# Block scales of both quantizers written in full width, turned, and applied behind the transposes; bias rows in other banks

**Profiler page.** How to read it: one execution, slowest core, us unless ns; L and a number is a source line. 1 busy time by engine, 2 the same in 40 slices (tenths; PEclk the granted TensorE clock), 3 DMA queues, 4 the chain that set the end, 5 groups by cost and what they waited for, 6 DMA issues and landing times.

```text
span 89.6 us, 1774 instructions; the slowest of 8 cores (88.8 to 89.6 us)
## 1 busy us (share of the span) xinstructions
PE 76.1 (85%) x636; PEld 63.0 (70%) x636; DVE 64.9 (72%) x148; ACT 51.4 (57%) x115; POOL 52.5 (59%) x72
## 2 busy tenths in 40 slices
PE   2999999999989779394999997999799987992940
PEld 2998887656857567273789995977599974791730
DVE  2473479599993999694999999993379670799421
ACT  0922176858789459989999878777320223222320
POOL 6179990000999996999999999900014780113050
PEclk9999999999999999999999999999999999999999
DMA  1986000001554635000000000000000000000001
GB/s 28 179 235 181 3 0 0 7 7 48 176 91 162 217 93 162 4 0 0 4 7 0 0 0 0 0 0 0 7 0 0 0 0 7 0 4 0 0 1 57
DMA packets 3805, 3.76 MB, mean 42 GB/s; under 512 B 506, under 2 KB 2772, under 8 KB 3796
## 3 DMA queue, kind: packets, MB, share of 16 engines
q1 hardware_dynamic: 3236, 3.17, 12.7%
q10 hardware_dynamic: 560, 0.48, 2.7%
HBM read 3.50 MB, written 0.15 MB: 41 GB/s over the span
## 4 chain that ended last, share of the span: by engine, by line
PE 55%; DVE 19%; ACT 13%; issue 8%; POOL 2%; POOLq 1%; DVEq 0%; ACTq 0%
PE bank L507 29%; PE bank L591 7%; DVE hs L869 4%; ACT bank L424 4%; ACT hc L432 3%; PE bank L604 2%; PE bank L550 2%; PE bank L541 2%; ACT E L416 2%; PE bank L533 2%; PE bank L703 1%; DVE st L892 1%; DVE E L218 1%; PE bank L709 1%; PE bank L527 1%
## 5 line engine op out<-in xcount | busy, mean ns | idle before, releaser
L507 PE MATMUL bank<-ident 128*128 128x128 f32 x206 | 29.7, 296 | 5.2 <-ACT hc L432 3.5
L507 PEld LDWEIGHTS bank<-ident 128*128 128x128 f32 x206 | 25.6, 153 | 8.7 <-ACT hc L432 5.0
L869 DVE TENSOR_TENSOR_SCAN hs<-bank,h0T,dB 128x256 f32<-128x256 f32 x32 | 21.8, 732 | 0.6 <-ACT bank L424 0.5
L320 POOL TENSOR_TENSOR dB<-du,Bbc 128x512 f32<-128x512 f32 x16 | 20.2, 1273 | 0.0
L424 ACT ACTIVATE bank<-delta,negA 128x256 f32<-128x256 f32 x32 | 14.0, 478 | 4.3 <-DVE hs L869 4.3
L218 POOL TENSOR_TENSOR E<-E,duT 128x512 f32<-128x512 f32 x8 | 10.2, 1272 | 0.8 <-ACT E L416 0.7
L507 PE MATMUL bank<-ident,hs 128*128 128x128 f32 x64 | 9.8, 275 | 0.6 <-DVE hs L869 0.6
L416 ACT ACTIVATE E<-bank 128x512 f32<-128x512 f32 x16 | 9.0, 597 | 2.1 <-PE bank L591 2.1
L432 ACT ACTIVATE hc<-bank,Ct 128x256 f32<-128x256 f32 x21 | 8.8, 471 | 1.1 <-PE bank L507 1.1
L507 PE MATMUL bank<-ident,hc 128*128 128x128 f32 x64 | 9.3, 273 | 0.0
L591 PE MATMUL bank<-diagA,rest 64*128 64x256 f32 x64 | 8.7, 399 | 0.3 <-ACT E L416 0.3
(11 more groups left out here) (154 smaller groups left out, 115.3 us busy)
## 6 DMA issues: line engine op xcount, KB each, us to landing
Bbc<-b_rows SPq DMA_DIRECT2D x7, 256.0 KB, 3.5
head<-in_head ACTq DMA_DIRECT2D x1, 320.0 KB, 5.0
Bbc<-b_rows SPq DMA_DIRECT2D x2, 128.0 KB, 3.5
wraw<-in_w_down SPq DMA_DIRECT2D x1, 176.0 KB, 4.6
xs<-in_x SPq DMA_DIRECT2D x1, 128.0 KB, 2.5
xs<-in_x ACTq DMA_DIRECT2D x1, 128.0 KB, 3.3
wraw<-in_w_gate SPq DMA_DIRECT2D x1, 128.0 KB, 4.2
wraw<-in_w_up SPq DMA_DIRECT2D x1, 128.0 KB, 3.9
```

What stands on the lines that cost most here:

```text
L320: nc.gpsimd.tensor_tensor(dB[:, state % HR], du1[:, :, :], row, ALU.mult).then_inc(S["dB_ready"], 1)
L507: return nc.tensor.matmul(out, src, ident[0:m, 0:m], start=start, stop=stop, is_transpose=True)
L869: nc.vector.tensor_tensor_scan(hs[:, state % HSR, dt], bank[DECAY[state % 2]][:, dt * W:(dt + 1) * W], dB[:, state % HR, dt], h0T[:, q, dt ...
```

**Timings so far.**

| | us |
|---|---|
| three runs: median (lowest to highest) | 92.94 (91.24 to 93.06) |
| the profiled execution's own time | 91.42 |
| its span, slowest core (all cores) | 89.6 (88.8 to 89.6) |
| PE busy | 76.1, 85% of the span |
| DVE busy | 64.9, 72% |
| POOL busy | 52.5, 59% |
| ACT busy | 51.4, 57% |

**Computes.**

```python
def fp4_quant_dequant(x):
    shape = x.shape
    xb = x.reshape(shape[:-1] + (shape[-1] // BLOCK, BLOCK))
    scale = jnp.max(jnp.abs(xb), axis=-1, keepdims=True) / 6.0
    scale = jnp.maximum(scale, jnp.float32(1e-12))
    xn = xb / scale
    idx = jnp.searchsorted(_MID, jnp.abs(xn))
    q = _GRID[idx] * jnp.sign(xn) * scale
    return q.reshape(shape)
...
    gate = fp4_linear(x, w_gate)
    y = fp4_linear(x, w_up)
    h = jax.nn.silu(gate) * y
    return fp4_linear(h, w_down)
...
x = x + _layernorm(_L0_attn_ref(_layernorm(x, axis=-1), ...), axis=-1)
x = x + _layernorm(_L0_ffn_ref(_layernorm(x, axis=-1), ...), axis=-1)
```

**Modification.** The scales `sc` and `sc2` are written by GpSimd at the full width of the values. TensorE turns them, ScalarE copies them to SBUF, and VectorE multiplies the turned values by the turned scales as it takes them out of PSUM. The multiplications ahead of the transposes and ScalarE's copies of the turned values go. The lift of quantizer 1 goes to PSUM. Both tiles' transposes of quantizer 2 now stand ahead of both down products. The bias matmuls move from steps 14 and 15 to 12 and 14, one of them to bank 1; state 13 is gathered before state 15 is turned. The warming transposes are counted anew. The bodies of `turned_strip` and `gathered` are those of the loop before, unchanged.

```diff
-WARM = {"hfqT": 70, "hqT": 32}
+WARM = (56, 12, 4, 14, 14)
...
-            "wM": 1, "oT": 2, "oc": 2, "w0": 3, "w1": 3, "w2": 2, ("sb", 0): 2, ("sb", 1): 3,
-            "hfqT": 1, ("g", 0): 2, ("up", 0): 5, ("g", 1): 6, ("up", 1): 7,
+            "wM": 1, "oT": 2, "oc": 2, "w0": 3, "w1": 3, "w2": 2, ("sb", 0): 1, ("sb", 1): 3,
+            "hfqT": 3, "scT": 4, "lift": 5, ("sc2T", 0): 4, ("sc2T", 1): 1, ("g", 0): 2, ("up", 0): 5, ("g", 1): 6, ("up", 1): 7,
...
-        hlift, ht, hfT = (sb(n, [P, C, DM]) for n in ("hlift", "ht", "hfT"))
+        ht, hfT = (sb(n, [P, C, DM]) for n in ("ht", "hfT"))
-        hqT = sb("hqT", [P, C, NF, P])
+        hqT, sc2T = sb("hqT", [P, C, NF, P]), sb("sc2T", [P, C, NF, P])
+        scT = sb("scT", [P, C * DM])
-        amax, recip, sc = sb("amax", [P, C, LB]), sb("recip", [P, C, LB]), sb("sc", [P, C, LB])
-        amax2, recip2, sc2 = sb("amax2", [P, C, HB]), sb("recip2", [P, C, HB]), sb("sc2", [P, C, HB])
+        amax, recip, sc = sb("amax", [P, C, LB]), sb("recip", [P, C, LB]), sb("sc", [P, C, DM])
+        amax2, recip2, sc2 = sb("amax2", [P, C, HB]), sb("recip2", [P, C, HB]), sb("sc2", [P, C, F])
...
             pool.wait_ge(S["am_ready"], 1)
             for j in range(C):
                 pool.wait_ge(S["rs4"], j + 1)
-                nc.gpsimd.tensor_scalar(sc[:, j], amax[:, j], rs345[:, j, 1, 0:1], LEAST, ALU.mult,
+                nc.gpsimd.tensor_scalar(blocks(sc[:, j]), spread(amax[:, j]), rs345[:, j, 1, 0:1], LEAST, ALU.mult,
                                         ALU.max).then_inc(S["sc_ready"], 1)
             for j in range(C):
                 pool.wait_ge(S["rs3"], j + 1)
...
                 nc.gpsimd.tensor_scalar(x1[:, j], z1[:, j], shift[:, j:j + 1], None, ALU.subtract).then_inc(S["x1_ready"], 1)
             for j in range(C):
                 pool.wait_ge(S["am2_ready"], j + 1)
-                nc.gpsimd.tensor_scalar(sc2[:, j], amax2[:, j], 1.0 / 6.0, LEAST, ALU.mult, ALU.max).then_inc(S["sc2_ready"], 1)
-            pool.wait_ge(S["low2_ready"], 1)
-            pool.wait_ge(S["sc2_ready"], 1)
-            nc.gpsimd.tensor_tensor(blocks(hht[:, 0]), blocks(hht[:, 0]), spread(sc2[:, 0]), ALU.mult).then_inc(S["hq_ready"], 1)
+                nc.gpsimd.tensor_scalar(blocks(sc2[:, j]), spread(amax2[:, j]), 1.0 / 6.0, LEAST, ALU.mult, ALU.max).then_inc(S["sc2_ready"], 1)
             for j in range(C):
                 pool.wait_ge(S["var5"], j + 1)
                 nc.gpsimd.tensor_tensor(rs345[:, j, 2, 0:1], var5[:, j:j + 1], halves[:, 2:3],
...
                                      scale=-1.0).then_inc(S["zc_ready"], 1)
             for j in range(C):
                 act.wait_ge(S["xn_ready"], j + 1)
-                nc.scalar.activation(hlift[:, j], hx[:, j], ACT.Abs, scale=MAGIC).then_inc(S["hfM_ready"], 1)
-            act.wait_ge(S["hfqT_ready"], 1)
-            nc.scalar.activation(flat(hfT), bank[BANK["hfqT"]][:, 0:C * DM], ACT.Copy).then_inc(S["hfT_ready"], 1)
+                nc.scalar.activation(bank[BANK["lift"]][:, tile(j)], hx[:, j], ACT.Abs, scale=MAGIC).then_inc(S["hfM_ready"], 1)
+            act.wait_ge(S["scT_ready"], 1)
+            nc.scalar.activation(scT[:, :], bank[BANK["scT"]][:, 0:C * DM], ACT.Copy).then_inc(S["scT_read"], 1)
             for j in range(C):
                 act.wait_ge(S["g_ready"], j + 1)
                 nc.scalar.activation(gth[:, j], bank[BANK["g", j]][:, 0:F], ACT.Silu).then_inc(S["th_ready"], 1)
             for j in range(C):
                 act.wait_ge(S["xn2_ready"], j + 1)
                 nc.scalar.activation(bank[BANK["g", j]][:, 0:F], hhx[:, j], ACT.Abs, scale=MAGIC).then_inc(S["hhM_ready"], 1)
-            for j in range(C):
-                act.wait_ge(S["hqT_ready"], j + 1)
-                nc.scalar.activation(flat(hqT[:, j, 0:NF - 1]), bank[BANK["hqT", j]][:, 0:(NF - 1) * P],
-                                     ACT.Copy).then_inc(S["hqT_act"], 1)
+                act.wait_ge(S["sc2T_ready"], j + 1)
+                f, m = FT[-1]
+                nc.scalar.activation(flat(sc2T[:, j, 0:NF - 1]), bank[BANK["sc2T", j]][:, 0:f], ACT.Copy)
+                nc.scalar.activation(sc2T[0:m, j, NF - 1], bank[BANK["sc2T", j]][0:m, f:f + P],
+                                     ACT.Copy).then_inc(S["sc2T_read"], 1)
             for j in range(C):
                 act.wait_ge(S["down_ready"], j + 1)
                 nc.scalar.activation(squares[:, j], bank[BANK["down", j]][:, 0:DM + 1], ACT.Square, scale=DM ** -0.5,
...
 ...
+            def turned_strip(state):
...
+            def gathered(state):
...
             for s in range(1, NS + 3):
+                ahead = s >= 3 and s == NS
+                if ahead:
+                    gathered(s - 3)
+                    turned_strip(s - 1)
+                if s >= 3 and not ahead:
+                    gathered(s - 3)
...
                         last = nc.tensor.matmul(bank[BANK["w2"]][0:m, i * DM:(i + 1) * DM], wt[:, 2 * NF * DM + f:2 * NF * DM + f + m],
                                                 centre[:, :], start=True, stop=True)
                     last.then_inc(S["wT_ready"], 1)
-                if s in (14, 15):
-                    j = 15 - s
+                if s in (12, 14):
+                    j = (12, 14).index(s)
                     pe.wait_ge(S["row_in"], 16)
-                    pe.wait_ge(S["wT_read"], 2 if j == 1 else 4)
+                    if j == 0:
+                        pe.wait_ge(S["start_ready"], NS // QUART)
+                    else:
+                        pe.wait_ge(S["wT_read"], 2)
                     nc.tensor.matmul(bank[BANK["sb", j]][:, 0:2 * DM], ones[:, 0:P], srb[:, :], start=True, stop=False)
 
             pe.wait_ge(S["outsr_ready"], 1)
...
                 last.then_inc(S["ot_ready"], 1)
 
             def turned_input():
-                pe.wait_ge(S["hfq_ready"], 1)
+                pe.wait_ge(S["low_ready"], 1)
                 for j in range(C):
                     last = transposed(bank[BANK["hfqT"]][:, tile(j)], ht[:, j])
                 last.then_inc(S["hfqT_ready"], 1)
...
                 nc.tensor.matmul(bank[BANK["up", j]][:, 0:F], hfT[:, j], wguT[:, 1, :], start=True,
                                  stop=True).then_inc(S["up_ready"], 1)
 
-            warm(Y, WARM["hfqT"])
+            def turned_scales(j):
+                pe.wait_ge(S["sc2_ready"], j + 1)
+                for i, (f, m) in enumerate(FT):
+                    last = transposed(bank[BANK["sc2T", j]][0:m, i * P:(i + 1) * P],
+                                      sc2[:, j, f:f + m])
+                last.then_inc(S["sc2T_ready"], 1)
+
+            warm(Y, WARM[0])
+            pe.wait_ge(S["sc_ready"], C)
+            for j in range(C):
+                last = transposed(bank[BANK["scT"]][:, tile(j)], sc[:, j])
+            last.then_inc(S["scT_ready"], 1)
+            warm(Y, WARM[1])
             pe.wait_ge(S["wT_read"], 4)
             turned_input()
-            pe.wait_ge(S["hfT_ready"], 1)
-            for j in range(C):
+            for j in range(C):
+                pe.wait_ge(S["hfT_ready"], j + 1)
                 gate(j)
                 up(j)
-            warm(Y, WARM["hqT"])
-            for j in range(C):
-                pe.wait_ge(S["hq_ready" if j == 0 else "hq1_ready"], 1)
+            warm(Y, WARM[2])
+            pe.wait_ge(S["scT_read"], 1)
+            turned_scales(0)
+            warm(Y, WARM[3])
+            turned_scales(1)
+            warm(Y, WARM[4])
+            pe.wait_ge(S["sc2T_read"], C)
+            for j in range(C):
+                pe.wait_ge(S["low2_ready"], j + 1)
                 for i, (f, m) in enumerate(FT[:-1]):
                     last = transposed(bank[BANK["hqT", j]][:, i * P:(i + 1) * P], hht[:, j, f:f + m])
                 last.then_inc(S["hqT_ready"], 1)
                 f, m = FT[-1]
                 transposed(bank[BANK["hqT2", j]][0:m, 0:P], hht[:, j, f:f + m]).then_inc(S["hqT2_ready"], 1)
-                pe.wait_ge(S["epsr_ready"], 1)
+            pe.wait_ge(S["epsr_ready"], 1)
+            for j in range(C):
                 nc.tensor.matmul(bank[BANK["down", j]][:, DM:DM + 1], ones[:, 0:P], epsr[:, :], start=True, stop=True)
-                pe.wait_ge(S["hqT_act"], j + 1)
+            for j in range(C):
                 for i, (f, m) in enumerate(FT):
+                    if i == 0:
+                        pe.wait_ge(S["hq_ready"], 2 * j + 1)
                     if i == NF - 1:
-                        pe.wait_ge(S["hqT_vec"], j + 1)
+                        pe.wait_ge(S["hq_ready"], 2 * j + 2)
                     last = nc.tensor.matmul(bank[BANK["down", j]][:, 0:DM], hqT[0:m, j, i], wdT[0:m, i], start=(i == 0),
                                             stop=(i == NF - 1))
                 last.then_inc(S["down_ready"], 1)
...
             for j in range(C):
```

(67 more changed lines are left out.)

**Effect.** Change in run time: -1.3%.

The changed kernel took 90.69 us (median of 7 runs, 90.47 to 90.76), the kernel before 92.0 in the same comparison (7 runs, 91.24 to 96.78). The ratio is 0.9873, with a 95% interval of 0.9832 to 0.9914: faster by 1.3%, clear of the noise and under 2%. The ratio leaves out executions in which the chip was in a slower state, as in the one of 96.78 us. The profiled execution took 90.74 with a span of 88.9 (before 91.42 and 89.6).

A forecast was written before the change was run, and what follows sets the result against it. Behind the last scan it saw one thread of short operations, each engine mostly waiting for another. Gains of 0.6 (hand-over), nothing (first quantizer) and 1.1 (second) sum to 1.7 us: 90.3 us, 8 times in 10 within 88.9 and 92.3.

The forecast's parts named there:

- The hand-over: From last scan to output product: earlier bias rows and state 13 gathered before the scan ends gain about 0.6 us.
- The first quantizer: Behind the hand-over: one product replaces scaling and copy, could give 0.6 us, but full-width scales and 12 warming transposes leave nothing.
- The second quantizer: Before the last down products: four VectorE products end near 84.7, last down product near 85.05 instead of 86.16; gain 1.1 us.

**Why the prediction was right in its sum and wrong in a step.**

The forecast was 90.3 us within 88.9 and 92.3, a gain of 1.7 us; the measured time is 90.69, 1.3 us under the 92.0 of the kernel before, and 1.3% by the ratio.

The main cause of the gain is two things, each worth about 0.6 us of the changed kernel's time. The first is the hand-over from the scan to the output product: the bias matmuls made in earlier steps and state 13 gathered ahead of state 15's turning. With it undone the kernel took 91.35 us, 0.66 more, and the traces show 0.64. The second is TensorE's clock, and not a shorter way through the quantizers. With the quantizers undone the kernel took 91.28 us, 0.59 more; with those old quantizers and merely 12 further warming transposes in front of the second one's it took 90.73, which is the changed kernel's time. From the first yg product (the first work behind the scan) to the last output operation an undisturbed core took 23.9 us with the old quantizers and with the new ones.

The kernel before left TensorE idle for 1.60 us ahead of the transposes of the second quantizer, and on 2 of 8 cores the last down product then ran at clock 0.50 (1.2 GHz) in 1.65 us instead of 0.94; their way was 0.73 and 0.96 us longer. The changed kernel has the scales' transposes and the warming ones in that place. Its longest idle time there is 1.19 us, and no core falls before its last down product. The program's time is that of its slowest core, and in 19 of 20 further executions of the kernel before that was a core whose clock had fallen (a mean of 0.970 or less, against 0.996 or more).

Step by step:

- The hand-over: the forecast had 0.6 us, from the bias matmul that held TensorE at the last scan's end and from state 13's gathering. Right: the way from the last scans to the first yg product fell from 3.84 to 3.20 us.
- The first quantizer: the forecast counted nothing, because 12 warming transposes would hold the values' transposes beyond the moment at which they are ready. The mechanism was right; the size was 0.17 us of loss. The queue is what binds: with 2 warming transposes instead of 12 the kernel took 89.87 us. The forecast's price of GpSimd's 128-column scales, 0.62 us each, was low: two took 1.50, and the scales' transposes, with the whole queue behind them, had to wait for them (0.75 us idle, released by GpSimd).
- The second quantizer: the forecast had a gain of 1.1 us. This is the step that failed. From the product of gate and up (hh) to the last output operation the slowest core went from 10.80 to 10.62 us, a gain of 0.18, which the 0.17 above takes back. The forecast placed VectorE's last product well (84.7 in the times of the kernel before; measured 84.20, which is 84.74 with the 0.54 us gained up to the gate product added). In part that was luck: the scales of 352 columns took GpSimd 1.39 us and not 1.0, the values' transposes began at 83.1 in the same times and not at 82.8, but from there to VectorE's last product it was 1.64 us and not 1.9. It then let the last down product end 0.35 us later, as if TensorE were free. TensorE was not: six transposes, the one-column matmuls (0.60 us) and the down products of both tiles (1.60 us) run one behind another and end 1.23 us behind VectorE. That is the term that was mis-sized, by 0.9 us: TensorE's own queue behind the transposes stood in no term of the sum. Putting the one-column matmuls ahead of the transposes, with 5 fewer warming ones, brought 0.16 us back; 4 instead of 14 warming transposes brought 0.55. The two savings in the warming, this one and the one in the first quantizer, were not run together.
- The granted clock: the forecast did not mention it. Its rows came from the slowest core of the profiled execution, whose clock was 1.000. Two other cores with mean clocks of 0.966 and 0.971 stood in the list of cores, and their last down product was the one place behind the hand-over where the change had something to give. The profiled executions show it: both had an undisturbed slowest core, and between them (91.42 and 90.74) lie 0.68 us, the hand-over alone. The sum came near the measured time by luck: an unseen 0.6 us stood in for part of a 1.1 us that was not there.

The Trainium skill, in "TensorE: Matmul & The Clock Gate" (Part 1, What's actually happening), says that a gate sets the array's clock by how busy the array has recently been, and passes half the pulses when it has been quiet. The traces agree in direction: 0.50 on some cores after the idle 1.60 us, 1.00 on all after an idle 0.29 us or 1.19 us. They add that the fall takes some cores and not others in one execution of the same program.

What stays open: the single gains do not add up. Beside a kernel before of 92.51 us the hand-over alone gave 1.23 us and the quantizers alone 1.16, 2.39 together; from 92.51 to the changed kernel's 90.69 it is 1.82, and in the changed kernel's own comparison, with a kernel before of 92.0, 1.3. The lists of cores tell the larger part. By the traces an undisturbed core is as long in the kernel before as in the one with the quantizers alone, so the 1.16 us are what the falls of the clock cost beside the old hand-over; beside the new one they cost 0.59. With the old hand-over the mean clock of a core went down to 0.956 and the slowest core took 90.7 us (median of 20 executions, against at most 89.7 for a core whose clock had not fallen); with the hand-over alone it went down to 0.961, and the slowest core took 89.2 to 90.0. Whether the new hand-over makes the falls rarer or later, or 4 executions (12 of 32 cores fell, against 84 of 160) are too few to tell, was not tested; nor was which part of the new quantizers keeps the clock up.

**What to carry to other kernels.**

Look at the granted clock of every core, not just of the slowest one profiled: where some lose it in the same stretch, the price (here 0.7 to 1.0 us of 91 on the cores traced) is paid by whichever core is late. Fill the idle time ahead of the last products first, since that needs one number, before rebuilding the work around it. And count warming instructions by when the awaited value is ready: they stand in TensorE's order, and 10 too many cost 0.82 us in one place and 0.55 in another.

When the work behind a long chain is priced, add up what the last engine still has in its own queue; the last operand's arrival is only a lower bound.

**What the runs showed of the hardware beyond the forecast.**

- An idle 1.60 us of TensorE, the same on all 8 cores, was followed by the half clock on 2 of 8 cores in the kernel before and on 3 of 8 with the hand-over alone, and with an idle 0.29 us on none of 8. The fall came 1.9 and 2.5 us after it had ended in the kernel before, while the engine was at work again, and cost 0.96 and 0.73 us. In 20 further executions of the kernel before, 84 of 160 cores had a mean clock of 0.973 or less; in the 33 executions of the changed kernel and of the variants without that idle 1.60 us every core had 0.987 or more.
- GpSimd's tensor_scalar took 0.316 us for 22 columns and 1.390 for 352 when the same 22 were broadcast over them, which is 3.3 ns for each further column. Its product of two operands took 0.78 us for the same 352 columns.
- At clock 1.00 twelve passes of the down product for both tiles ran as one block of 1.60 us, while two separate ones of six took 0.94 each.
